# Two graph layers in one pass over a sparse 400 MB matrix: five source bands instead of three, and two tiles to a gather

## The chip, the cores and the metric

One core of a Trainium2 chip. The metric is the device time of one execution in microseconds.

## What is computed

`x` is 10000 x 128, `adj` is 10000 x 10000 in float32, with about two entries per row beside the diagonal.

```
h  = item @ W_item.T + b_item
x1 = layernorm(x + relu(adj @ h + x @ W_user.T + b_user))
d  = sum(adj, axis=1) ** -0.5
out = layernorm(x1 + relu((d[:, None] * adj * d[None, :]) @ x1 @ W1))
```

With y = d * (x1 @ W1) the second layer needs adj @ y. The entries of `adj` are found while it streams in, so that both products become sparse: rows are gathered and multiplied by a small scatter table.

## The kernel before

The 10000 rows are 79 tiles of 128 (the last has 16). A loop of `ITERS` iterations is written out by hand as a software pipeline: in iteration i, tile i is read and folded, tile i-1 has its entries found, tile i-2 gets its list, and so on to y of tile i-6, stored in iteration i-7. Each engine runs its instructions in this order, so one that waits holds up all that stand behind it on its engine.

- **Stream.** SyncE loads each tile of `adj` in four pieces of 1.25 MB into a ring of seven (L383). ScalarE takes the sign of each piece (L786), TensorE folds it with powers of two into one PSUM bank (L581, 20 matmuls per tile), and `find` on VectorE reads up to 16 entries per row out of the bank.
- **Lists.** `offsets` and `entry_fields` (TensorE, L590 to L600) with `row_steps` and `entries` (VectorE) sort a tile's entries into three bands of source rows (tiles 0 to 25, 26 to 51 and 52 to 78), each with 128 places. One place is one SBUF partition: `jall` holds the source row, `rall` the row in the tile, `vall` the value.
- **First layer.** GpSimd issues three gathers of values and three of rows of `item` per tile (`gather_items`, L515, L519). `aggregate`, `project` and the steps behind them give x1 and y, whose scaling `scale_y` is VectorE's (L1065).
- **Second layer.** A chunk is one tile with one band. It needs a gather of 128 rows of y from HBM (`gather_y`, L485), a table made on VectorE (`scatter2`, L1071) and a product on TensorE (L653 or L703). A chunk can run as soon as y of its whole band is stored. Up to four run in each iteration (`EARLY`), 158 in all, each into a PSUM slot of its own, which VectorE adds to `zacc` (`add_chunk`, L1083, L1086). The order is worked out ahead in `early` and `order`.
- **The rest.** After the loop, 79 chunks of the last band are left, one per tile. For each tile TensorE multiplies `zacc` by the identity (L699) and adds the product of the chunk in the same bank (L703); ScalarE applies relu (L859), VectorE adds x1 and takes the moments (L1167 to L1169), ScalarE normalizes four tiles at a time (L853) and SyncE stores them (L413). Here GpSimd does nothing but issue gathers; a ring of eight buffers (`GRING`) lets it run ahead of TensorE.

`count_faults` and the flag decide whether the lists held everything; if not, a dense second version of the whole computation runs.

## Time and profile before

| | us |
|---|---|
| median of 3 runs (lowest, highest) | 1327.88 (1327.19, 1328.35) |
| the profiled execution, its span | 1329.53, 1327.7 |
| busy: TensorE, VectorE, ScalarE, GpSimd | 1056.3, 959.2, 877.8, 737.0 |
| mean granted TensorE clock | 0.771 |
| largest group: sign of a piece (ScalarE, L786) | 721.7 |
| largest group on TensorE: fold (L581) | 510.3 |
| gathers of y on GpSimd (L485), 237 of them | 236.8 |

The span is a sum of two stages with different limits: the stream of `adj`, which ends between 1110 and 1130 us, and what has to follow it. A share of busy time over the whole span mixes the two, so the views below are read stretch by stretch. In a timeline a row may stand for several instructions of one line (xcount), and its duration runs from the first one's start to the last one's end.

### The profile page before, as it was taken

Reading aid. Unit: us, or ns where it says so; the run is one execution under the profiler, and the core shown is the slowest. Engines: PE = TensorE matmul, PEld = TensorE weight load, DVE = VectorE, ACT = ScalarE, POOL = GpSimd, SP = SyncE. Lnnn points to the kernel's source line nnn. Section 1 sums busy time; section 2 is a strip of 40 time slices with the busy share of each in tenths; the row PEclk is TensorE's granted clock in tenths of the full one; section 3 lists DMA queues with packets and bytes.
Section 4 is the critical chain, followed back from the end, with each engine's and each line's share of the span. In section 5 each row is a group of like instructions: output and inputs, shape, how many; then the busy total and the mean of one; then the engine's idle time right before and its main releaser. Section 6 shows DMA issues by size and latency. Waiting matters only on the chain.

```text
span 1327.7 us, 20914 instructions
## 1 busy us (share of the span) xinstructions
PE 1056.3 (80%) x4983; PEld 691.7 (52%) x4983; DVE 959.2 (72%) x5160; ACT 877.8 (66%) x1210; POOL 737.0 (56%) x907
## 2 busy tenths in 40 slices
PE   3778898878888888788778888778778786966785
PEld 1445555555555555455445555445555454645664
DVE  2476766867767767887777777788778877747776
ACT  6677777877777767676776777676677665301555
POOL 1345435344444476665545445666766765477775
PEclk9688767887767777878887678797888988657555
DMA  9999999999999999999999999999999995011232
GB/s 383 405 406 382 387 399 383 386 410 400 408 375 405 409 355 394 374 383 395 401 407 357 389 395 402 362 402 392 355 397 381 388 385 159 21 25 37 81 90 78
DMA packets 111409, 442.89 MB, mean 334 GB/s; under 512 B 24546, under 2 KB 65242, under 8 KB 71284
## 3 DMA queue, kind: packets, MB, share of 16 engines
q1 hardware_dynamic: 66004, 410.46, 77.7%
q0 software_dynamic: 22752, 20.79, 5.4%
q10 hardware_dynamic: 22528, 10.25, 2.8%
q8 instruction: 45, 0.74, 0.2%
q14 instruction: 80, 0.66, 0.1%
HBM read 441.62 MB, written 10.24 MB: 340 GB/s over the span
## 4 chain that ended last, share of the span: by engine, by line
DMA 39%; PE 30%; DVE 12%; issue 10%; ACT 4%; POOL 2%; SPq 1%; ACTq 0%; POOLq 0%; DVEq 0%
DMA arena<-in_adj_dram 37%; PE bank L581 14%; ACT signs L786 3%; PE bank L609 2%; PE bank L600 2%; DMA Gy<-y_scratch,jall 2%; POOL Gy L485 2%; PE bank L633 2%; PE bank L653 2%; PE bank L634 1%; PE bank L627 1%; PE bank L703 1%; PE bank L635 1%; DVE agg L1045 1%; SPq L391 1%
## 5 line engine op out<-in xcount | busy, mean ns | idle before, releaser
L786 ACT ACTIVATE signs<-arena 128x2500 bf16<-128x2500 f32 (+1 forms) x316 | 721.7, 2284 | 159.8 <-DMA arena<-in_adj_dram 154.0
L581 PE MATMUL bank<-signs,pow 128*128 128x500 bf16 (+1 forms) x1580 | 510.3, 466 | 203.4 <-ACT signs L786 202.2
L581 PEld LDWEIGHTS bank<-signs,pow 128*128 128x128 bf16 (+1 forms) x1580 | 157.0, 113 | 424.5 <-ACT signs L786 243.8
L519 POOL DMA_INDIRECT G<-in_L_gnn_item_feat_dram,jall x237 | 237.6, 1002 | 72.3 <-issue 68.6
L485 POOL DMA_INDIRECT Gy<-y_scratch,jall x237 | 236.8, 999 | 72.2 <-issue 68.2
L515 POOL DMA_INDIRECT vraw<-in_adj_dram,vix x237 | 227.6, 960 | 74.1 <-issue 70.8
L509 POOL TENSOR_TENSOR vix<-rel,tile_base 128x3 uint32<-128x3 uint32 x79 | 14.7, 187 | 354.2 <-DVE vall L1030 303.1
L962 DVE COPY fields<-bank 128x19 f32<-128x19 f32 x79 | 14.0, 177 | 131.2 <-PE bank L594 131.1
L600 PEld LDWEIGHTS bank<-fields,steps_m 128*128 128x128 f32 x474 | 97.0, 275 | 22.2 <-issue 11.5
L1045 DVE SCALAR_TENSOR_TENSOR agg<-own,diag,bank 128x129 f32<-128x129 f32 x79 | 27.5, 348 | 102.8 <-PE bank L609 102.8
L842 ACT ACTIVATE sq<-agg 128x2 f32<-128x2 f32 x79 | 15.9, 202 | 127.0 <-DVE agg L1054 126.6
L609 PEld LDWEIGHTS bank<-G,M 128*128 128x128 f32 x474 | 80.4, 232 | 15.1 <-issue 5.6
L600 PE MATMUL bank<-fields,steps_m 128*128 128x20 f32 x474 | 85.4, 315 | 2.3 <-DVE steps_m L963 2.3
L609 PE MATMUL bank<-G,M 128*128 128x129 f32 x474 | 79.7, 314 | 0.0
L805 ACT COPY aggT<-bank 128x128 f32<-128x128 f32 x79 | 20.6, 261 | 82.5 <-PE bank L627 81.5
L1071 DVE TENSOR_SCALAR My<-iota_e,rall,vall 128x128 f32<-128x128 f32 x237 | 73.4, 356 | 0.0
L1035 DVE TENSOR_SCALAR M<-iota_e,rall,vall 128x128 f32<-128x128 f32 x237 | 68.1, 346 | 2.9
L703 PE MATMUL bank<-Gy,My 128*128 128x128 f32 x158 | 54.0, 441 | 20.4 <-DMA Gy<-y_scratch,jall 15.5
L653 PE MATMUL bank<-Gy,My 128*128 128x128 f32 x316 | 56.2, 317 | 14.6 <-issue 9.8
L653 PEld LDWEIGHTS bank<-Gy,My 128*128 128x128 f32 x316 | 51.8, 224 | 25.4 <-issue 13.7
L971 DVE TENSOR_REDUCE low_all<-bank 128x1 f32<-128x500 f32 x79 | 53.0, 671 | 14.9 <-PE bank L581 14.9
L859 ACT ACTIVATE arena<-bank,scales 128x128 f32<-128x128 f32 x79 | 27.3, 360 | 51.8 <-PE bank L703 51.7
(153 smaller groups left out, 1975.2 us busy)
## 6 DMA issues: line engine op xcount, KB each, us to landing
arena<-in_adj_dram SPq DMA_DIRECT2D x312, 1250.0 KB, 18.7
own<-in_L_gnn_item_feat_dram ACTq DMA_DIRECT2D x78, 64.0 KB, 8.0
y_scratch<-arena ACTq DMA_DIRECT2D x78, 64.0 KB
out_dram<-arena SPq DMA_DIRECT2D x19, 256.0 KB
arena<-in_x_dram SPq DMA_DIRECT2D x9, 512.0 KB, 21.7
vraw<-in_adj_dram,vix POOLq DMA_INDIRECT x237
G<-in_L_gnn_item_feat_dram,jall POOLq DMA_INDIRECT x237, 6.1
Gy<-y_scratch,jall POOLq DMA_INDIRECT x237, 5.7
```

The source lines that it names most:

```text
L485: pool.indirect_dma_start(G2[c % GRING][:, :], None, y_dram[0:known, :], bass.IndirectOffsetOnAxis(ap=jall[:, t * CH + q:t * CH + q + 1], ...
L515: pool.indirect_dma_start(vraw[r][:, q:q + 1], None, adj_flat, bass.IndirectOffsetOnAxis(ap=vix[r][:, q:q + 1], axis=0)).then_inc(s_vg[r], 16)
L519: pool.indirect_dma_start(G[r][:, q, 0:D], None, item, bass.IndirectOffsetOnAxis(ap=jall[:, t * CH + q:t * CH + q + 1], axis=0), bounds_ch ...
L581: last = nc.tensor.matmul(psM[t % 2][:, 0:CW], pow2[0:n, blk, :], src[0:n, j * CW:(j + 1) * CW], start=(blk == 0), stop=(blk == NB - 1))
L600: last = nc.tensor.matmul(psF4[:, q, :], steps_m[:, q, :], fields[t % 2][:, :], start=True, stop=True)
L609: last = nc.tensor.matmul(psG, M[t % 2][:, q, :], G[r][:, q, :], start=(q == 0), stop=(q == CH - 1))
L653: nc.tensor.matmul(psL[n], M2[c % MRING][:, :], G2[c % GRING][:, :], start=True, stop=True).then_inc(s_L2, 1)
L703: nc.tensor.matmul(psL2[t % len(psL2)], M2[c % MRING][:, :], G2[c % GRING][:, :], start=False, stop=(c == last_chunk[t])).then_inc(s_L2, 1)
L786: nc.scalar.activation(signs[k % SIGN_RING][0:n, :], piece[k % ADJ_RING][0:n, :], ACT.Sign, accum_out=sgn_all[0:n, t, p:p + 1]).then_inc(s ...
L971: nc.vector.tensor_reduce(low_all[:, t:t + 1], m, AX_X, ALU.min)
L1035: last = nc.vector.tensor_scalar(M[t % 2][:, q, :], iota_e[:, :], rall[:, c:c + 1], vall[:, c:c + 1], ALU.is_equal, ALU.mult)
L1071: nc.vector.tensor_scalar(M2[c % MRING][:, :], iota_e[:, :], rall[:, at:at + 1], vall[:, at:at + 1], ALU.is_equal, ALU.mult).then_inc(s_M2, 1)
```

## The change

The source rows are split in five bands that end at tiles 29, 42, 55, 67 and 79. The first is wide and keeps 128 places. The other four are narrow and get 64 places each, in the lower or upper half of the partitions by the parity of band and tile. Tiles 2k and 2k+1 then share a list of 128 places per narrow band: one gather and one scatter table serve both, and each of the two takes the product of its own half of the partitions. There are 79 + 4 * 40 = 239 chunks instead of 237. `merge` collects the lists of pairs, for eight tiles at a time. A tile's chunks of one iteration are summed in PSUM, and VectorE adds that sum to `zacc` instead of every chunk. Two products on different halves may not write one bank at the same time, so `sum_chunks` and the loop of the rest wait on TensorE's own semaphore between them.

In the rest, the chunks come first and the identity between a lower and an upper half. The tables of the rest (`M2late`) lie in the arena that the stream has left and are built ahead. `scale_y` and the store of y go to ScalarE in iteration i-6, behind the fourth sign. `count_faults` comes after the loop, the flag at tile 12 of the rest. Worked out from the two schedules: 168 chunks run early (158 before), 71 are left for the rest (79 before); of the early ones 24 are issued from iteration 79 on (27 before).

The core of the diff (left out: arrays and semaphores, the planner's helpers, the same step for the lists' other fields, the flag):

```diff
-    BT = (NT // 3, 2 * (NT // 3), NT)
-    THR = (BT[1] * P, BT[0] * P, 0)
-    LAST_TILE = (NT - 1, BT[1] - 1, BT[0] - 1)
...
+    ENDS = (29, 42, 55, 67, NT)
+    NBD = len(ENDS)
+    WIDE = NBD - 1
+    LAST_TILE = tuple(e - 1 for e in reversed(ENDS))
+    THR = tuple(e * P for e in reversed(ENDS[:-1])) + (0,)
+    CAP = (HALFP,) * WIDE + (P,)
+    NP = (NT + 1) // 2
...
+    STAGES = 8
...
+    def half(b, t):
+        if b == WIDE:
+            return slice(0, P)
+        return slice(0, HALFP) if b % 2 == t % 2 else slice(HALFP, P)
...
+        n = MERGE if lo + MERGE < NT - 4 else 2
...
+    def tiles_of(unit):
+        b, n = unit
+        return [n] if b == WIDE else [t for t in (2 * n, 2 * n + 1) if t < NT]
...
+    def place(b, t):
+        return 1 if b == WIDE else 0 if half(b, t).start == 0 else 2
...
+    units = [(WIDE, t) for t in range(NT)] + [(b, k) for b in range(WIDE) for k in range(NP)]
...
+        ready = [u for u in units if u not in order and LAST_TILE[u[0]] <= i - 7
+                 and merges[merge_of[tiles_of(u)[-1]]][1] - 1 <= i - 7]
...
+            if len(now) < EARLY and apart(tiles_now, now + [u]):
+                now.append(u)
...
+    order += number(range(NT), [u for u in units if u not in order])
...
+    rest_of = [in_turn(t, range(NEARLY, len(order))) for t in range(NT)]
...
+        M2late = [after_stream(P) for c in range(NEARLY, len(order))]
...
+                if c - GRING >= NEARLY:
+                    pool.wait_ge(s_rest, last_use(c - GRING) + 1)
+                else:
+                    pool.wait_ge(s_L2, max(c - (GRING - 1), 0))
+                if b == WIDE:
+                    index = jall[:, n * CH + CH - 1:n * CH + CH]
+                else:
+                    pool.wait_ge(s_mrg, merge_of[tiles_of(order[c])[-1]] + 1)
+                    index = jpair[:, b, n:n + 1]
...
+            def product(into, c, t, tables, first, last):
+                if c < NEARLY:
+                    pe.wait_ge(s_M2, c + 1)
+                else:
+                    pe.wait_ge(s_M2late, c - NEARLY + 1)
                 pe.wait_ge(s_G2[c % GRING], 16 * (c // GRING + 1))
-                pe.wait_ge(s_acc, c - n)
-                nc.tensor.matmul(psL[n], M2[c % MRING][:, :], G2[c % GRING][:, :],
-                                 start=True, stop=True).then_inc(s_L2, 1)
+                h = half(order[c][0], t)
+                return nc.tensor.matmul(into, tables[h, :], G2[c % GRING][h, :], start=first, stop=last)
+
+            def sum_chunks(i):
+                pe.wait_ge(s_acc, sums_until[i] - len(early_sums[i]))
+                kind, whole = [None, None], None
+                for (e, n), (t, chunks) in zip(slots(i), early_sums[i]):
+                    for c in chunks:
+                        k = place(order[c][0], t)
+                        if k == 1:
+                            whole = c
+                        elif kind[e] not in (None, k):
+
+                            pe.wait_ge(s_L2, whole + 1)
+                        kind[e] = kind[e] if k == 1 else k
+                        ins = product(psL[e][n], c, t, M2[c % MRING], c == chunks[0], c == chunks[-1])
+                        if early_last_use(i, c) == t:
+                            ins.then_inc(s_L2, 1)
...
+            pe.wait_ge(s_acc, NSUMS)
+            pe.wait_ge(s_mread, NT)
+            pe.wait_ge(s_y, NT)
+            nhalf = 0
+            for t in range(NT):
+                if t in bare:
+                    pe.wait_ge(s_scaled, bare.index(t) + 1)
+                pe.wait_ge(s_u, max(t - (len(psL2) - 1), 0))
+                into = psL2[t % len(psL2)]
+                ahead_of = [c for c in rest_of[t] if place(order[c][0], t) < 2]
+                after = [c for c in rest_of[t] if place(order[c][0], t) == 2]
+                if not ahead_of:
+                    ahead_of, after = after, []
+                for c in ahead_of:
+                    product(into, c, t, M2late[c - NEARLY], c == ahead_of[0], False)
+                ins = nc.tensor.matmul(into, ident[:, :], zacc[:, t, :], start=False, stop=not after)
+                if after:
+                    ins.then_inc(s_half, 1)
+                    nhalf += 1
+                    pe.wait_ge(s_half, nhalf)
+                for c in after:
+                    ins = product(into, c, t, M2late[c - NEARLY], False, c == after[-1])
+                ins.then_inc(s_rest, 1)
...
-                nc.tensor.matmul(psL2[t % len(psL2)], ident[:, :], zacc[:, t, :], start=True, stop=False)
-                for c in (chunk_of[c] for c in rest_of[t]):
-                    pe.wait_ge(s_M2, c + 1)
-                    pe.wait_ge(s_G2[c % GRING], 16 * (c // GRING + 1))
-                    nc.tensor.matmul(psL2[t % len(psL2)], M2[c % MRING][:, :], G2[c % GRING][:, :],
-                                     start=False, stop=(c == last_chunk[t])).then_inc(s_L2, 1)
...
+            def scale_y(t):
+                act.wait_ge(s_W1, t + 1)
+                act.wait_ge(s_x1, t + 1)
+                nc.scalar.activation(zacc[:, t, :], psW, ACT.Copy, scale=scales[:, t, 0:1]).then_inc(s_y, 1)
...
-                if live(i - 7):
-                    store_y(i - 7)
...
+                if live(i - 6):
+                    scale_y(i - 6)
+                    store_y(i - 6)
...
+                for b in range(2):
+                    nc.vector.tensor_tensor(steps_m[:, 0:2, half(b, t)],
+                                            iota_e[:, 0:HALFP].unsqueeze(1).to_broadcast([P, 2, HALFP]),
+                                            psS[:, b:WIDE:2].unsqueeze(2).to_broadcast([P, 2, HALFP]), ALU.is_ge)
+                nc.vector.tensor_tensor(steps_m[:, 2, :], iota_e[:, :], psS[:, WIDE:NBD].to_broadcast([P, P]),
                                         ALU.is_ge).then_inc(s_steps, 1)
...
+                link(nc.vector.tensor_tensor(above[:, :, :], picked[:, :].unsqueeze(1).to_broadcast([P, NBD, SLOTS]),
+                                             thr_tab[:, :].unsqueeze(2).to_broadcast([P, NBD, SLOTS]), ALU.is_gt))
+                nc.vector.tensor_reduce(cs_all[:, t, 1:NS], above[:, :, :], AX_X, ALU.add).then_inc(s_codes, 1)
...
+            def merge(g):
+                lo, hi = merges[g]
+                dve.wait_ge(s_val, hi)
+                dve.wait_ge(s_idx, hi)
+                for e in range(min(2, hi - lo)):
+                    n = (hi - lo - e + 1) // 2
+                    k = slice(lo // 2, lo // 2 + n)
+                    for b in range(2):
+                        h = half(b, e)
+                        for pair, lists in ((jpair, jall), (rpair, rall), (vpair, vall)):
+                            of = lists[h, :].rearrange("p (t q) -> p q t", q=CH)[:, 0:2, lo + e:hi:2]
+                            last = nc.vector.tensor_copy(pair[h, b:WIDE:2, k], of)
+                last.then_inc(s_mrg, 1)
...
+            def add_sums(i):
+                at = sums_until[i] - len(early_sums[i])
+                dve.wait_ge(s_L2, chunks_until[i])
+                for n, ((e, m), (t, chunks)) in enumerate(zip(slots(i), early_sums[i])):
+                    if first_sum[t] == at + n:
+                        dve.wait_ge(s_yst[t % RING], stored(t))
+                        nc.vector.scalar_tensor_tensor(out=zacc[:, t, :], in0=zacc[:, t, :], scalar=diag[:, t:t + 1],
+                                                       in1=psL[e][m], op0=ALU.mult, op1=ALU.add).then_inc(s_acc, 1)
+                    else:
+                        dve.wait_ge(s_acc, sum_of_latest(t, at + n) + 1)
+                        nc.vector.tensor_tensor(zacc[:, t, :], zacc[:, t, :], psL[e][m], ALU.add).then_inc(s_acc, 1)
...
+                if live(i - 3) and i - 2 == merges[merge_of[i - 3]][1]:
+                    merge(merge_of[i - 3])
+                if i > NT:
+                    room = [c for c in range(ahead, len(order)) if last_use(c) <= i - 3][:AHEAD]
+                    build_ahead(ahead + len(room))
+            count_faults()
```

## Rows read from the trace of the kernel before

**Rows 1.** The page's 40 slices of the span: granted clock, DMA share.

```profile
PEclk9688767887767777878887678797888988657555
DMA  9999999999999999999999999999999995011232
```

**Rows 2.** The page's chain that ended last, by engine.

```profile
DMA 39%; PE 30%; DVE 12%; issue 10%; ACT 4%; POOL 2%; SPq 1%; ACTq 0%; POOLq 0%; DVEq 0%
```

**Rows 3.** Timeline of GpSimd after the stream: start, duration, instruction, idle time before it.

```profile
1174.68 0.20 POOL L509 TENSOR_TENSOR vix<-rel,tile_base 128x3 uint32<-128x3 uint32 x1
...
1176.48 0.98 POOL L515 DMA_INDIRECT vraw<-in_adj_dram,vix  x1 [1.33 <-issue]
...
1316.03 1.00 POOL L485 DMA_INDIRECT Gy<-y_scratch,jall  x1 [0.30 <-issue]
```

**Rows 4.** Timeline of TensorE in the rest: start, duration, instruction.

```profile
1217.83 0.80 PE L699 MATMUL bank<-arena,ident 128*128 128x128 f32 x2 [0.83 <-DVE arena L1086]
...
1244.03 0.64 PE L699 MATMUL bank<-arena,ident 128*128 128x128 f32 x2
1244.46 0.67 PE L703 MATMUL bank<-Gy,My 128*128 128x128 f32 x2
...
1318.41 0.77 PE L703 MATMUL bank<-Gy,My 128*128 128x128 f32 x2
```

**Rows 5.** Timeline of TensorE, iterations 81 and 82; L633 has 2 active rows.

```profile
1191.19 0.42 PE L626 MATMUL bank<-ident,agg 128*128 128x128 f32 x1
...
1192.92 0.45 PE L642 MATMUL bank<-ident,arena 128*128 128x128 f32 x1
1193.29 0.79 PE L633 MATMUL bank<-bias,rs 2*128 2x128 f32 x2
1194.02 0.80 PE L634 MATMUL bank<-WuT,xT 128*128 128x128 f32 x2
1194.60 0.63 PE L635 MATMUL bank<-WiT,aggT 128*128 128x128 f32 x2
1195.03 1.50 PE L609 MATMUL bank<-G,M 128*128 128x129 f32 x6
...
1196.75 1.68 PE L653 MATMUL bank<-Gy,My 128*128 128x128 f32 x8
```

**Rows 6.** Timeline of VectorE: the first and last of the fault count, one tile's period.

```profile
1208.51 0.48 DVE L1093 TENSOR_REDUCE arena<-sgn_all 128x79 f32<-128x316 f32 x1
...
1212.44 0.06 DVE L1110 MEMSET bad<- 128x1 f32 x1
...
1223.28 0.32 DVE L1071 TENSOR_SCALAR My<-iota_e,rall,vall 128x128 f32<-128x128 f32 x1
...
1224.26 0.31 DVE L1071 TENSOR_SCALAR My<-iota_e,rall,vall 128x128 f32<-128x128 f32 x1
```

**Rows 7.** Stretches: us, busy by engine (count), granted clock, DMA share, GB/s.

```profile
700.00:1000.00 300.00, 244.34 (x1237) 159.27 (x1235) 229.54 (x1242) 212.03 (x268) 179.82 (x216) 0.82 0.98 383
...
1140.00:1144.00 4.00, 4.00 (x14) 2.15 (x14) 3.58 (x29) 1.86 (x2) 0.34 (x2) 0.50 0.00 0
...
1200.00:1204.00 4.00, 2.80 (x18) 2.21 (x18) 2.93 (x14) 0.47 (x3) 3.09 (x4) 1.00 0.23 64
...
1244.00:1264.00 20.00, 17.59 (x63) 14.09 (x62) 15.88 (x73) 11.81 (x35) 15.13 (x17) 0.50 0.30 86
```

**Rows 8.** Timeline of TensorE in 1140 to 1143: a fold of the 16-row tile.

```profile
1140.69 2.26 PE L581 MATMUL bank<-signs,pow 16*128 16x500 bf16 x5
```

**Rows 9.** Timeline in the stream: one iteration's products and additions, and L633, L634.

```profile
601.79 1.05 PE L653 MATMUL bank<-Gy,My 128*128 128x128 f32 x8
...
604.91 1.11 DVE L1083 SCALAR_TENSOR_TENSOR arena<-arena,diag,bank 128x128 f32<-128x128 f32 x4
...
608.04 0.48 PE L633 MATMUL bank<-bias,rs 2*128 2x128 f32 x2
...
608.46 0.49 PE L634 MATMUL bank<-WuT,xT 128*128 128x128 f32 x2
```

More of the change, by code:

```diff
@@ L1 @@
+import collections
+import itertools
 from contextlib import ExitStack
@@ L19 @@
 CH = 3
+HALFP = P // 2
+MERGE = 8
 RING = 3
@@ L23 @@
 EARLY = 4
-LATE = 4
+LSLOTS = 4
+AHEAD = 6
 GRING = 8
@@ new lines, in place, with number, apart @@
+    def place(b, t):
+        return 1 if b == WIDE else 0 if half(b, t).start == 0 else 2
+    def number(tiles, units):
+        use = {u: max(t for t in tiles if t in tiles_of(u)) for u in units}
+        return sorted(units, key=lambda u: (use[u], place(u[0], use[u]), u[0]))
+    def apart(tiles, units):
+        latest = {}
+        for t in tiles:
+            for b in sorted((u[0] for u in units if t in tiles_of(u)), key=lambda b: place(b, t)):
+                if b == WIDE:
+                    latest = {}
+                elif latest.setdefault(t % 2, place(b, t)) != place(b, t):
+                    return False
+        return True
@@ L69, in gnn_kernel @@
         now = []
-        for q in (2, 1):
-            for t in range(NT):
-                if len(now) < room and (t, q) not in listed_chunks and t <= i - 8 and LAST_TILE[q] <= i - 8:
-                    now.append((t, q))
-                    listed_chunks.add((t, q))
-        early.append(now)
-    early += [[], []]
-    chunk_of, order = {}, []
-    for now in early:
-        for c in now:
-            chunk_of[c] = len(order)
-            order.append(c)
-    NEARLY = len(order)
-    rest_of = []
@@ new lines, in gnn_kernel @@
+        tiles_now = sorted({t for u in now for t in tiles_of(u)})
+        now = number(tiles_now, now)
+        early.append([len(order) + n for n in range(len(now))])
+        order += now
+        early_sums.append([(t, in_turn(t, early[i])) for t in tiles_now])
+    early += [[], []]
+    early_sums += [[], []]
+    NEARLY = len(order)
+    sums_until = list(itertools.accumulate(len(x) for x in early_sums))
+    chunks_until = list(itertools.accumulate(len(x) for x in early))
+    NSUMS = sums_until[-1]
@@ new lines, in gnn_kernel, with slots @@
+    first_sum, last_sum = {}, {}
+    for n, t in enumerate(t for now in early_sums for t, _ in now):
+        first_sum.setdefault(t, n)
+    bare = [t for t in range(NT) if t not in first_sum]
+    order += number(range(NT), [u for u in units if u not in order])
+    assert len(order) == len(units)
+    rest_of = [in_turn(t, range(NEARLY, len(order))) for t in range(NT)]
+    def slots(i):
+        count = [0, 0]
+        out = []
+        for t, _ in early_sums[i]:
+            out.append((t % 2, count[t % 2]))
+            count[t % 2] += 1
+        assert max(count) <= LSLOTS
+        return out
@@ L532, in _ @@
             wait_stored(NT - 1)
-            for c in range(NEARLY, NT * CH):
+            for c in range(NEARLY, len(order)):
                 gather_y(c)
@@ L678, in _ @@
                     fold(i, 3)
-                for n, c in enumerate(chunk_of[c] for c in early[i - 1]):
-                    sum_chunk(c, n)
+                if i >= 1:
+                    sum_chunks(i - 1)
                 if live(i - 1):
@@ L926, in _ @@
             nc.vector.memset(cs_all[:, :, 0], 0.0)
-            for q in range(CH):
-                nc.vector.memset(band_floor[:, q:q + 1], float(THR[q]))
+            for b in range(NBD):
+                nc.vector.memset(thr_tab[:, b:b + 1], float(THR[b]))
+                nc.vector.memset(cap_tab[:, b:b + 1], float(CAP[b]))
+            for e in range(2):
+                for b in range(NBD):
+                    nc.vector.memset(band_floor[e][half(b, e), b // 2:b // 2 + 1], float(THR[b]))
+            nc.vector.tensor_scalar(entry_no[HALFP:P, 0:2], entry_no[HALFP:P, 0:2], float(-HALFP), None, ALU.add)
             for b in range(RING):
@@ new lines, in _, with sum_of_latest, build_ahead @@
+            tile_of_sum = [t for now in early_sums for t, _ in now]
+            def sum_of_latest(t, n):
+                return max(m for m in range(n) if tile_of_sum[m] == t)
+            ahead = NEARLY
+            def build_ahead(upto):
+                nonlocal ahead
+                while ahead < upto:
+                    dve.wait_ge(s_sign[PIECES - 1], NT)
+                    dve.wait_ge(s_diag, NT)
+                    scatter2(ahead, M2late[ahead - NEARLY], s_M2late)
+                    ahead += 1
```

207 lines of the change are left out of this document (99 added, 108 removed).

## The prediction

> **What bounds the kernel now.** I read the page's slices first [rows 1]. The DMA share is 9 in 33 of 40 slices, 0 to 5 after that: a stream bound by transfers up to about 1110 us, and a stage of some 210 us without that limit. The page's chain [rows 2] gives DMA 39% and TensorE 30% of the span, a mean over both, so the timelines of the second stage decide. GpSimd [rows 3] starts the last tile's gathers at 1176.48 and issues the last one at 1316.03, each 1.00 us with 0.30 us of its own issue before it. That is 6 gathers for tile 78, 23 early ones of iterations 80 to 86 and 79 of the rest: 108 in 140.6 us, 1.30 us each, without a gap. From 1176 on gathers set the pace, 1.30 us per tile in the rest. TensorE starts the rest at 1217.83 and ends it at 1318.41 + 0.77 = 1319.2 [rows 4]; the span ends 8.5 us later. In between it needs only two products per tile: from 1244.03 to 1244.46 an identity takes 0.43 us, and it waits in every tile.
>
> **What is removed.** Behind tile 78's six gathers stand 20 early ones and 71 of the rest instead of 23 and 79: 11 x 1.30 = 14.3 us less on GpSimd. If gathers stayed the bound, this would be the whole result. The product per chunk and the addition per chunk that VectorE loses are looked at below.
>
> **What is added in the rest.** In tiles 0 to 23 one half product and the identity, from tile 24 on two half products, the identity and a wait of TensorE on itself between identity and upper half (tile 78 has five; I count it as the others). A half product streams the same 128 columns, so I give it the 0.43 us of a whole one.
>
> To that comes a price for changing the number of active rows. In [rows 5] L642 (128 rows, one instruction, 0.21 us) is followed by L633 (2 rows), L634 and L635 (128 rows): from 1192.92 to L609 at 1195.03 are 2.11 us, where 0.21 + 3 x 0.43 = 1.50 would do without a break. L633 to L634 alone takes 0.73. So two changes cost 0.61, one 0.30 us. No row shows 64 rows; the ends are 0 (treated like 128) and 0.30 (like 2). I take 0.30, as all rows with fewer than 128 come with such a break. The Trainium skill (TensorEngine Tiling (Array Packing), Key Properties) says that changing the tiling mode, not just the tile, drains TensorE; that agrees with these rows and would hold for 64 rows, which no row shows.
>
> Tiles 0 to 23: two products and two changes, 0.86 + 0.60 = 1.46 us. From tile 24: three products 1.29, two changes 0.60, and about 0.1 for the semaphore (an estimate: L633's span ends 0.06 after L634 starts, a wait has to see that end first), 1.99 us. The upper half of one tile and the lower half of the next use different rows and banks and stand next to each other. If they ran side by side, one product would vanish: 1.56 us. No row shows two such products; L634 and L635 follow each other at 0.43 to 0.58. I take the middle, 1.8. In the same section the Trainium skill says that different tiles can execute in parallel, which alone would give 1.56 and the rest 14 us less.
>
> Sum: 24 x 1.46 + 55 x 1.8 = 35 + 99 = 134 us, against 101.4 now. GpSimd's 71 gathers (92 us) fit inside and wait, through the new wait on `s_rest` in front of each gather that reuses a buffer. VectorE's period of 0.98 us per tile with a table [rows 6] fits too, and loses the first 42 tables to `build_ahead`.
>
> **At which clock.** These prices are of the lower level. The granted clock was 0.50 from 1244 to 1264, with identity and product alternating [rows 7]. It was 1.00 from 1200 to 1204, after full-height products without a gap (L609 to L653, [rows 5]). And it was 0.50 from 1140 to 1144 although TensorE was busy 4.00 of 4.00 us, with folds of a 16-row tile [rows 8]. The new rest has more breaks and half of its products at half height, so I take 0.50 (1.2 GHz) throughout.
>
> **Before the rest.** In the stream TensorE was busy 244, VectorE 230 of 300 us, DMA share 0.98 [rows 7]. One iteration has 1.05 us of products and 1.11 of additions [rows 9]. At worst 8 half products and 8 additions stand there, about 1 us more on either, and in 6-product iterations four changes of 0.2 (L633 to L634 takes 0.42 at the upper level, [rows 9]) and two products more, 1.3 us. Both engines have over 2 us free per 13.3 us tile, so transfers hide this; without that cover it is some 25 iterations x 1.1 = 27 us. `merge`'s twelve small copies per eight tiles lie there too, as do the scaling and store on ScalarE, which had 88 of 300 us idle and holds back only the next sign with them. In the drain nothing is hidden. Up to 1176 I add 2 us: four more additions (0.28 each) and slower sums once. From there an iteration's six products need six changes and two more products, 4.1 instead of 2.0 us. Iteration 81 ends with ten gathers, 13.0 us, and 2.4 for the last one to land (the rest's last gather is issued at 1316.03, its product starts at 1318.41, [rows 3, 4]). Four iterations follow: 82 takes 7.2 now, from 1191.19 to 1198.43 [rows 5], and 9.3 then; the others have less beside their products and get 7, 6.5 and 4.8, an estimate, the last with its addition. The rest starts 43 us after the first gather, at 1176.5 + 2 + 43 = 1221.5. `count_faults` (1208.51 to 1212.50, [rows 6]) moves from before the last additions to before VectorE's first tile; ScalarE does not need that until its first normalization.
>
> **Total.** 1221.5 + 134 + 8.5 = 1364 us for the span. The execution shown has 1329.53 with a span of 1327.7 and the median is 1327.88; 1.8 us outside the span and 1.65 for the median cancel. Forecast 1364, 36 us slower (2.7%): the gathers' 14 us are won and TensorE becomes the bound.
>
> **Rivals.**
> - *Gathers stay the bound (faster).* It decides at 1.30 us per tile on TensorE, from tile 24 on. At the upper clock level a product is half as long, a change about 0.2: 0.64 + 0.4 + 0.1 = 1.15 us. Gathers of the rest start 34 to 39 us after 1177.5, when y of tile 78 is stored; 70 x 1.30 later the last one is issued, and from there to the end are 11.7 as now (1316.03 to 1327.7): 1314 to 1319, say 1317. For it: the clock rises after dense products. Against it: 0.50 in 1244 to 1264, and then breaks at every tile.
> - *Half products cost no change, only the wait on itself (slower, less so).* Without the 0.60 a tile has 0.86, then 1.29 + 0.4 (an isolated product of 0.77 against 0.43, [rows 4]) = 1.68: 24 x 0.9 + 55 x 1.65 = 112 us, 1342.
> - *The stream grows too.* If VectorE or TensorE loses its cover in the iterations with eight sums, up to 27 us come on top: 1375 to 1391. Against it: the free time in [rows 7].
> - *It does not do what it says.* A list over 64 or 128 entries would start the dense version, some milliseconds. Counted from the inputs, the fullest narrow list has 60, the fullest wide one 117 entries: 1 in 100.
>
> **How the numbers follow.** The forecast gets 0.54, with 1347 to 1378 (1.56 to 1.99 us per tile, 4 us either way before the rest). Gathers as the bound 0.25, no price for a change 0.14, a longer stream 0.06, the dense version 0.01. 0.2%, about 2.7 us, is what a measurement of this kernel can tell from no change. Nearly all of the second case lies below 1325.2 (0.24); between it and the third a few parts end within 0.2% (0.05); the remainder is slower, 0.71. For 8 in 10 the range runs from 1316, into the faster case, to 1380.
>
> **What would show it.** Right: in the rest TensorE has no idle time, GpSimd's gathers wait on it, the granted clock is near 0.50, an identity between half products starts 0.7 us or more after the product before it, and the rest lasts over 120 us. Wrong: gathers still 1.30 us apart to the end with TensorE waiting on them, or a granted clock near 1.00 there. The stream should end within 5 us of now; if not, its cover was thinner than I read it.

## The result and the profile after

The changed kernel takes 1371.76 us (median of 4 runs, 1369.15 to 1373.82) against 1327.8 us, a ratio of 1.033 (95% interval 1.0312 to 1.0349). The profiled execution has a span of 1369.8 us, 42.1 us more than before.

Three stretches make up the difference. The slices and the chain of the page after are read first:

```profile
PEclk9677777767787769877888777787788775555555
DMA  9999999999999999999999999999999970011222
```

```profile
PE 10%; issue 0%; ACT 0%; DVE 0%; ACTq 0%; DVEq 0%
```

Against [rows 1] the last seven slices are all at a granted clock of 0.5, where before had 0.5 to 0.8. The chain, a mixture of engines in [rows 2], now follows TensorE alone for a tenth of the span, which is the whole rest. GpSimd's timeline gives the end of the stream (start, duration, instruction):

```profile
1183.06 0.20 POOL L601 TENSOR_TENSOR vix<-rel,tile_base 128x3 uint32<-128x3 uint32 x1
...
1183.71 0.98 POOL L607 DMA_INDIRECT vraw<-in_adj_dram,vix  x1 [0.15 <-issue]
```

Tile 78's first gather starts at 1183.71 against 1176.48 [rows 3]. TensorE's timeline after, at the start of the rest, in its middle and at its end (L754: products, L819: identity):

```profile
1234.03 0.77 PE L754 MATMUL bank<-Gy,arena 64*128 64x128 f32 x2 [0.75 <-DVE arena L1235]
1234.72 0.79 PE L819 MATMUL bank<-arena,ident 128*128 128x128 f32 x2
1235.45 0.79 PE L754 MATMUL bank<-Gy,arena 64*128 64x128 f32 x2
1236.17 0.79 PE L819 MATMUL bank<-arena,ident 128*128 128x128 f32 x2
...
1300.06 0.87 PE L754 MATMUL bank<-Gy,arena 64*128 64x128 f32 x4
1300.85 0.79 PE L819 MATMUL bank<-arena,ident 128*128 128x128 f32 x2
1301.70 0.87 PE L754 MATMUL bank<-Gy,arena 64*128 64x128 f32 x4
...
1360.30 1.22 PE L754 MATMUL bank<-Gy,arena 64*128 64x128 f32 x4
```

The first tiles alternate between 64 and 128 rows every 0.72 us, so a tile takes 1.45 us (1234.72 to 1236.17, and so on). From tile 24 on, four instructions of L754 take 0.87 us: that is two products, the upper half of one tile and the lower half of the next, in little more than the 0.79 us that the first tiles show for one. A tile takes 1.64 us (1300.06 to 1301.70). The rest lasts from 1234.03 to 1360.30 + 1.22 = 1361.5, which is 127.5 us; in [rows 4] it was 101.4.

| stretch | before | after | difference |
|---|---|---|---|
| start to tile 78's first gather | 1176.5 | 1183.7 | +7.2 |
| from there to the rest | 41.3 | 50.3 | +9.0 |
| rest | 101.4 | 127.5 | +26.1 |
| behind it | 8.5 | 8.3 | -0.2 |

The stretches after (us, busy of TensorE, its weight load, VectorE, ScalarE, GpSimd; granted clock, DMA share, GB/s), to be read beside [rows 7], and GpSimd's costliest group from 1234 to 1362 with its idle time:

```profile
1190.00:1230.00 40.00, 32.10 (x103) 21.58 (x103) 20.16 (x84) 4.36 (x18) 24.23 (x25) 0.50 0.12 31
1230.00:1260.00 30.00, 29.14 (x85) 20.11 (x84) 20.38 (x84) 11.11 (x32) 13.05 (x13) 0.50 0.13 35
1260.00:1300.00 40.00, 38.97 (x138) 26.25 (x136) 20.66 (x88) 19.12 (x56) 19.96 (x21) 0.50 0.23 65
1300.00:1360.00 60.00, 57.94 (x220) 39.49 (x220) 38.15 (x158) 27.69 (x81) 34.93 (x35) 0.50 0.23 63
```

```profile
L577 POOL DMA_INDIRECT Gy<-y_scratch,jpair x66 | 66.0, 1000 | 58.3 <-PE bank L754 29.2 <-PE bank L819 20.5 <-issue 8.5
```

TensorE is busy 97% of the time at 0.50, and the gathers wait 49.7 us for it. The bound has moved from GpSimd to TensorE.

### The profile page after: what moved, and what is told of

It is laid out like the page before. It is cut to its first block and busy times, and to the rows that moved or that the text cites. A ratio compares the mean times of both kernels' runs of the same rounds, so it can differ in the third digit from the quotient of the medians.

```text
span 1369.8 us, 22206 instructions
## 1 busy us (share of the span) xinstructions
PE 1148.6 (84%) x5299; PEld 728.5 (53%) x5299; DVE 1011.1 (74%) x5286; ACT 893.7 (65%) x1289; POOL 742.7 (54%) x912
## 5 line engine op out<-in xcount | busy, mean ns | idle before, releaser
L673 PE MATMUL bank<-signs,pow 128*128 128x500 bf16 (+1 forms) x1580 | 525.1, 477 | 162.2 <-ACT signs L912 161.5
L577 POOL DMA_INDIRECT Gy<-y_scratch,jpair x160 | 160.2, 1001 | 92.7 <-issue 37.8
L692 PEld LDWEIGHTS bank<-fields,steps_m 128*128 128x128 f32 x474 | 102.7, 290 | 24.2 <-issue 14.1
L577 POOL DMA_INDIRECT Gy<-y_scratch,jall x79 | 79.0, 999 | 35.8 <-issue 26.3
L692 PE MATMUL bank<-fields,steps_m 128*128 128x22 f32 x474 | 90.6, 330 | 1.7 <-DVE steps_m L1104 1.7
L1099 DVE COPY fields<-bank 128x21 f32<-128x21 f32 x79 | 14.1, 179 | 104.8 <-PE bank L686 100.1
L754 PE MATMUL bank<-Gy,My 64*128 64x128 f32 (+1 forms) x516 | 77.5, 328 | 13.1 <-DMA Gy<-y_scratch,jpair 9.4
L991 ACT ACTIVATE arena<-bank,scales 128x128 f32<-128x128 f32 x79 | 28.7, 364 | 79.8 <-PE bank L754 49.8
L754 PEld LDWEIGHTS bank<-Gy,My 64*128 64x128 f32 (+1 forms) x516 | 58.5, 210 | 39.3 <-issue 26.0
L754 PE MATMUL bank<-Gy,arena 64*128 64x128 f32 x274 | 69.0, 491 | 3.9 <-DVE arena L1235 0.7
L926 ACT ACTIVATE arena<-bank,scales 128x128 f32<-128x128 f32 x79 | 28.3, 358 | 66.2 <-PE bank L744 66.2
```

Source lines behind the costliest of these rows:

```text
L577: pool.indirect_dma_start(G2[c % GRING][:, :], None, y_dram[0:known, :], bass.IndirectOffsetOnAxis(ap=index, axis=0), bounds_check=known - ...
L673: last = nc.tensor.matmul(psM[t % 2][:, 0:CW], pow2[0:n, blk, :], src[0:n, j * CW:(j + 1) * CW], start=(blk == 0), stop=(blk == NB - 1))
L692: last = nc.tensor.matmul(psF4[:, q, :], steps_m[:, q, :], fields[t % 2][:, :], start=True, stop=True)
L754: return nc.tensor.matmul(into, tables[h, :], G2[c % GRING][h, :], start=first, stop=last)
L926: nc.scalar.activation(zacc[:, t, :], psW, ACT.Copy, scale=scales[:, t, 0:1]).then_inc(s_y, 1)
L991: nc.scalar.activation(zacc[:, t, :], psL2[t % len(psL2)], ACT.Relu, scale=scales[:, t, 0:1]).then_inc(s_u, 1)
```

## The experiments

Times are medians with the lowest and highest run; the three positions are those of the profiled execution of each kernel. "X" is the start of tile 78's first gather.

| kernel | us | ratio (95%) | X | X to the rest | rest |
|---|---|---|---|---|---|
| before | 1327.1 to 1328.1 | 1 | 1176.5 | 41.3 | 101.4 |
| after | 1371.76 (1369.2 to 1373.8) | 1.031 to 1.035 | 1183.7 | 50.3 | 127.5 |
| half_identity | 1349.33 (1344.6 to 1352.6) | 1.013 to 1.020 | 1187.4 | 45.1 | 103.8 |
| no_identity | 1345.82 (1343.4 to 1347.0) | 1.011 to 1.015 | 1190.3 | 45.1 | 99.7 |
| full_rest | 1341.15 (1333.5 to 1348.8) | 1.008 to 1.014 | 1183.0 | 45.5 | 99.6 |
| full_rest_wait | 1348.42 (1337.7 to 1353.4) | 1.008 to 1.017 | 1191.3 | 50.1 | 101.8 |
| full_drain | 1342.30 (1337.5 to 1345.7) | 1.008 to 1.015 | 1183.9 | 45.2 | 99.9 |
| full_deep | 1339.43 (1337.0 to 1349.4) | 1.007 to 1.011 | 1194.4 | 50.3 | 94.1 |
| whole_early | 1362.00 (1359.1 to 1369.6) | 1.022 to 1.030 | 1182.7 | 43.4 | 127.5 |
| few_adds | 1369.10 (1367.9 to 1369.3) | 1.029 to 1.032 | 1181.2 | 50.1 | 127.5 |
| lean_early | 1361.13 (1351.7 to 1368.7) | 1.019 to 1.027 | 1187.6 | 43.5 | 127.5 |
| y_vector | 1379.97 (1375.8 to 1381.7) | 1.036 to 1.041 | 1191.2 | 50.2 | 127.5 |
| fill_stream | 1364.11 (1363.4 to 1367.1) | 1.027 to 1.030 | 1175.4 | 50.3 | 127.5 |
| before_y_scalar | 1328.22 (1326.7 to 1333.4) | 0.9995 to 1.002 | 1174.9 | 41.3 | 101.5 |

One caution for X: after, full_rest, full_rest_wait, no_identity, half_identity, full_drain and full_deep issue the same instructions up to the last tiles of the stream, and X lies between 1183.0 and 1194.4. A difference of a few us in X between two profiles says nothing by itself. The rest, in contrast, is 127.5 us in each kernel that leaves it alone.

### The rest: the third product, the wait, or the change of rows

**half_identity** keeps the number of products, the wait and the height of the halves, and takes the change away: the identity takes 64 rows too, and so leaves half of the earlier sums out.

```diff
-                ins = nc.tensor.matmul(into, ident[:, :], zacc[:, t, :], start=False, stop=not after)
+                h = half(order[ahead_of[-1]][0], t)
+                ins = nc.tensor.matmul(into, ident[h, :], zacc[h, t, :], start=False, stop=not after)
```

> The identity's product of the rest takes only the 64 rows of the half product ahead of it, so half of the earlier sums are left out of the result. A tile keeps its number of products and TensorE its wait on itself; only the changes of rows are gone. Theory (the changes are what costs): 0.43 us between products at the half clock, the gathers or VectorE set the pace, a rest of 98 to 106 us and 1339 to 1350 us in all. Rival (the third product costs, with or without a change): a rest of 120 us or more and 1363 us or more.

The rest took 103.8 us, the time was 1349.33. TensorE's timeline in its rest (L754: products, L820: the halved identity) and the stretch around it:

```profile
1290.54 0.87 PE L754 MATMUL bank<-Gy,arena 64*128 64x128 f32 x4
1291.21 0.63 PE L820 MATMUL bank<-arena,ident 64*128 64x128 f32 x2
1291.90 0.87 PE L754 MATMUL bank<-Gy,arena 64*128 64x128 f32 x4
1292.56 0.63 PE L820 MATMUL bank<-arena,ident 64*128 64x128 f32 x2
1293.25 0.87 PE L754 MATMUL bank<-Gy,arena 64*128 64x128 f32 x4
```

```profile
1260.00:1300.00 40.00, 38.29 (x178) 29.46 (x176) 25.64 (x113) 23.35 (x70) 26.94 (x27) 0.50 0.28 80
```

At the same granted clock, 0.50, with the same products, a tile takes 1.355 us (1290.54 to 1293.25 for two) in place of 1.64. The two changes of a tile from 24 on cost 0.29 us together, and the rest lost 23.7 us. The rival, that the third product costs with or without a change, falls. Nor is an identity of 64 rows shorter in itself: it takes 0.63 us here, and one of 128 rows at the same clock takes 0.63 in full_rest below (1228.98).

**no_identity** leaves the product out altogether.

```diff
-                ins = nc.tensor.matmul(into, ident[:, :], zacc[:, t, :], start=False, stop=not after)
```

> The rest leaves the identity's product out, so the sums made earlier are missing in the result, and TensorE has only half products there: no change of rows, one product less, the wait on itself kept. Theory (the changes of rows are what makes a tile of the rest 1.45 to 1.65 us): gathers at 1.30 us set the pace, a rest of 95 to 103 us and 1338 to 1348 us in all. Rival (half-height products at the half clock with the wait between them are slow in themselves): a tile stays above 1.45 us and the time above 1357 us.

The rest took 99.7 us, within the theory's range. TensorE's timeline:

```profile
1280.71 9.79 PE L754 MATMUL bank<-Gy,arena 64*128 64x128 f32 x32 [0.43 <-DMA Gy<-y_scratch,jpair]
...
1290.65 5.14 PE L754 MATMUL bank<-Gy,arena 64*128 64x128 f32 x16 [0.16 <-DMA Gy<-y_scratch,jpair]
```

Sixteen products, eight tiles, take 9.94 us, 1.24 us per tile, after which TensorE waits for a gather: there, gathers set the pace again.

**full_rest** computes everything, with no half product in the rest. A table of 256 columns holds the rows of both tiles, and each tile takes its 128 columns.

```diff
+                if c >= NEARLY:
+                    at = P if place(order[c][0], t) == 2 else 0
+                    return nc.tensor.matmul(into, tables[:, at:at + P], G2[c % GRING][:, :], start=first, stop=last)
...
-                if after:
-                    ins.then_inc(s_half, 1)
-                    nhalf += 1
-                    pe.wait_ge(s_half, nhalf)
```

> The rest's products are made at full height: the table of a pair's chunk has 256 columns and each tile takes its 128, so no product of the rest has 64 rows, TensorE does not wait for itself, and the number of products stays at 3 a tile with the identity's. Theory (the rest is long because of the changes of rows and the wait): three products of 0.43 us, 79 tiles at about 1.3 us, so a rest of some 103 us in place of 127 us, and 1345 to 1350 us in all, or, if it falls behind the gathers, 1335 to 1345 us. Rival (the third product itself at the half clock, or a conflict elsewhere, holds the rest): it stays above 120 us and the time within 5 us of 1372 us.

1341.15 us, in the range given for a rest that falls behind the gathers. TensorE's timeline at its start and two stretches:

```profile
1228.42 0.77 PE L757 MATMUL bank<-Gy,arena 128*128 128x128 f32 x2 [0.75 <-DVE arena L1242]
1228.98 0.63 PE L824 MATMUL bank<-arena,ident 128*128 128x128 f32 x2
1229.40 0.63 PE L757 MATMUL bank<-Gy,arena 128*128 128x128 f32 x2
```

```profile
1190.00:1230.00 40.00, 30.67 (x118) 21.60 (x118) 24.36 (x90) 4.65 (x18) 26.71 (x27) 0.63 0.13 34
...
1260.00:1300.00 40.00, 26.22 (x200) 24.50 (x201) 28.85 (x128) 24.24 (x78) 30.74 (x31) 0.96 0.31 90
```

A product and an identity are 0.42 us apart in place of 0.72, and the granted clock rises to 0.96, although TensorE is busy only 26 of 40 us.

**full_rest_wait** is full_rest with the wait back:

```diff
+                if after:
+                    ins.then_inc(s_half, 1)
+                    nhalf += 1
+                    pe.wait_ge(s_half, nhalf)
```

> As the run with the rest at full height, but TensorE still waits for its own product ahead of a tile's last one. It prices the wait alone. Theory (changes of rows are what costs, the wait costs the rest of a product that is on its way, about 0.3 us on 55 tiles at most): between the time of the run without the wait and 16 us more, so 1345 to 1365 us. Rival (the wait costs nothing, since the product behind it would have waited for its weights anyway): within 2 us of the run without it.

The rest took 101.8 us, 2.2 more than without the wait. The times (1348.42 against 1341.15) overlap in their ranges, and the profiled execution lost 8.3 us in X and 4.6 on the way to the rest, where it has no edit. So between full-height products, with TensorE waiting for others anyway, the wait costs about 2 us of the rest. Its price at the half clock without slack is read from half_identity instead. From the identity to the pair that waits for it are 0.69 us (1291.21 to 1291.90) where products without a wait follow each other at 0.43, so 0.26 us. The pair itself takes 0.67 to the next identity, where one product would take 0.43 and two in a row 0.86. How much of these 0.24 us belongs to starting again behind the wait, and how much to two halves side by side, was not parted.

### The gathers

**full_deep** gives the rest's gathers 16 buffers, in the arena that the stream has left.

```diff
+DRING = 16
...
+        for c in range(len(order)):
+            b = c % GRING if c < NEARLY else (GRING + c - NEARLY) % DRING
```

> The rest at full height, with 16 buffers for the rest's gathers in place of 8 (the eight new ones where the stream's tiles were) and eight tables per iteration built ahead in place of six; everything is computed. Theory (with TensorE's products cheap, the rest is held by gathers that wait for a buffer, 14.5 us in the run with the rest at full height): gathers at 1.30 us through the rest, 1325 to 1334 us in all, level with the kernel before or a little slower, since the stream's 7 us and the drain's 4 us stay lost. Rival (VectorE and ScalarE hold the rest): 1338 to 1344 us as without the buffers.

The time, 1339.43 us, is the rival's, the rest's 94.1 us more the theory's (71 gathers at 1.30 are 92). In the profiled execution the drain took 50.3 us where full_rest's took 45.5, with the same instructions, and the 5.5 us of the rest are gone again: from X to the end 1347.7 - 1194.4 = 153.3 us, in full_rest 1336.1 - 1183.0 = 153.1. What TensorE waited for in full_rest is in the view of its line of products (idle time in us, times):

```profile
  ACT arena L992: 16.7, 10
  DVE arena L1234: 12.4, 13
  DMA Gy<-y_scratch,jpair: 6.6, 4
```

Relu on ScalarE (which frees a bank) and the tables on VectorE held it longer than gathers did. In full_deep the same view has relu alone, 29.1 us in 17 waits, and next to nothing for gathers or tables. More buffers alone do not bring the 14 us back.

### The drain

**whole_early** lets every product before the rest take all 128 rows.

```diff
-                h = half(order[c][0], t)
+                h = half(order[c][0], t) if c >= NEARLY else slice(0, P)
```

> Every product of stream and drain takes all 128 rows of its table and its gather, so none of them changes the number of rows; each tile then gets its neighbour's half of the list as well, which is not the sum that the reference asks for. The rest stays as it is. Theory (in the stream only VectorE's additions cost, in the drain the changes of rows do): tile 78's first gather stays within 2 us of 1183.7, the rest starts 41 to 46 us behind it in place of 50, and the time is 1363 to 1369 us. Rival for the stream (changes of rows there): 1176 to 1179 us for that gather and 1353 to 1361 us in all. Rival for the drain (something else holds it): the rest starts 49 to 51 us behind that gather.

From X to the rest 43.4 us in place of 50.3, the rest unchanged, X within the caution above: the theory's values for the drain; the time, 1362.00, lies just below its range. The stretch from 1190 to 1230:

```profile
1190.00:1230.00 40.00, 29.89 (x120) 22.43 (x120) 24.46 (x100) 4.61 (x17) 28.04 (x29) 0.67 0.14 36
```

The granted clock is 0.67 there, 0.50 in the changed kernel, so this run alone can't part the changes of rows from the clock. The others can. The stretch from X to the rest, in the changed kernel, in half_identity, whose edit lies behind it, and in lean_early, whose early products all take 128 rows:

```profile
1183.71:1234.03 50.32, 40.06 (x128) 26.51 (x128) 23.13 (x93) 4.71 (x19) 30.89 (x31) 0.50 0.11 27
```

```profile
1187.39:1232.52 45.13, 34.34 (x128) 23.14 (x128) 23.02 (x93) 4.72 (x19) 30.68 (x31) 0.61 0.12 30
```

```profile
1187.59:1231.07 43.48, 31.80 (x127) 23.61 (x128) 23.29 (x93) 4.71 (x19) 30.92 (x31) 0.62 0.12 31
```

The first two have the same instructions of TensorE in this stretch, and the second has some 10 us at 1.00 in it (1211 to 1221). So do full_rest and no_identity, with 45.5 and 45.1 us. full_deep, few_adds, y_vector and fill_stream are at 0.50 throughout like the changed kernel, and need 50.1 to 50.3; full_rest_wait, with about 3 us at 1.00, needs 50.1. So those 10 us at 1.00 go with some 5 us of the drain, and the changes of rows cost some 2 us at a like clock (45.1 against 43.5). Why the clock rose in some of these kernels and not in others was not found.

**full_drain** is full_rest with the last 24 early chunks at full height.

```diff
+                if c >= FULLFROM:
+                    at = P if place(order[c][0], t) == 2 else 0
```

> The rest at full height as in the run before, and the 24 chunks of the last seven iterations as well, with tables of 256 columns where the stream's tiles were; everything is computed. Theory (the 50 us from tile 78's first gather to the rest are changes of rows too): 40 to 45 us from that gather to the rest and 1326 to 1337 us in all, with less spread than the run with the rest alone. Rival (gathers, not products, hold the drain): 45 to 50 us and 1339 to 1346 us, as with the rest alone.

1342.30 us, 45.2 us from X to the rest, as in full_rest, and its granted clock, 0.61, is that of full_rest and half_identity in this stretch too. The numbers are the rival's, but what holds the drain at some 45 us was not isolated.

### The stream

**y_vector** undoes the move of `scale_y` and its store.

```diff
-                if live(i - 6):
-                    scale_y(i - 6)
-                    store_y(i - 6)
...
+                if live(i - 6):
+                    scale_y(i - 6)
```

(The first part stood on ScalarE, the second on VectorE; the store returns to iteration i-7.)

> The scaling of y goes back to VectorE and its store to its old place, all else as in the changed kernel. Theory (ScalarE's scaling, in order ahead of the next tile's first sign, is why the stream ended 7 us later): tile 78's first gather starts at about 1177 us again and the time is 1364 to 1367 us. Rival (the eight additions on VectorE and the halved products are): VectorE gets 79 operations more, the stream ends no earlier, and the time is 1370 to 1385 us.

1379.97 us, 8.2 slower, with no run inside the range of the changed kernel. My theory of ScalarE's scaling falls. That the move helps is not shown: drain and rest are those of the changed kernel, so nearly the whole loss is X, and X at 1191.2 lies inside the range that kernels with the same stream show.

**before_y_scalar** makes only this move in the kernel before, to ScalarE behind the fourth sign:

```diff
+                if live(i - 6):
+                    scale_y(i - 6)
+                    store_y(i - 6)
...
-                if live(i - 6):
-                    scale_y(i - 6)
```

> The kernel before, with nothing changed but the scaling of y, which ScalarE does behind the fourth sign, and the store behind it. Theory (ScalarE's scaling lengthens the stream): tile 78's first gather starts 5 to 7 us later and the time is 1333 to 1336 us. Rival (it needs the additions and half products beside it): within 1.5 us of 1328 us, or a little faster, since VectorE does less.

1328.22 us, no difference.

**few_adds** makes additions five to eight one column wide.

```diff
+                    w = slice(0, 1) if n >= 4 else slice(0, D)
...
-                        nc.vector.tensor_tensor(zacc[:, t, :], zacc[:, t, :], psL[e][m], ALU.add).then_inc(s_acc, 1)
+                        nc.vector.tensor_tensor(zacc[:, t, w], zacc[:, t, w], psL[e][m][:, w], ALU.add).then_inc(s_acc, 1)
```

> In the 15 iterations with eight sums the additions five to eight take 1 of the 128 columns; the other 127 columns of these chunks are left out of the result. Waits, products and gathers stay. Theory (VectorE's additions are what the stream lacks cover for, as the run with the scaling back on VectorE says): tile 78's first gather starts at 1175 to 1179 us in place of 1183.7, and the time is 1363 to 1368 us. Rival (TensorE's half products and their changes of rows lengthen the stream): it stays at 1182 to 1185, and the time at 1370 to 1374 us.

1369.10 us, 2.7 us less, with X at 1181.2: between the two cases, nearer to the rival, and not more than X moves by itself.

**lean_early** joins few_adds and whole_early:

```diff
+                    w = slice(0, 1) if n >= 4 else slice(0, D)
...
+                h = half(order[c][0], t) if c >= NEARLY else slice(0, P)
```

> Both edits to the early sums at once: in the iterations with eight sums the additions five to eight take 1 of 128 columns (the other columns of these chunks are left out), and every product before the rest takes all 128 rows (so each tile gets its neighbour's half of the list as well). Waits, gathers and the rest stay. Theory (additions and changes of rows each lengthen the stream a little, and together make up the 7 us): tile 78's first gather at 1174 to 1178 us, the rest 41 to 44 us behind it, 1350 to 1357 us in all. Rival (neither is the cause; the stream's end moves between runs, or the scaling on ScalarE and the gathers of pairs hold it): that gather at 1181 us or later, 1358 to 1364 us in all.

1361.13 us with a range of 17 us: inconclusive. Neither additions nor changes of rows were shown to explain X.

**fill_stream** came from comparing stretches. Tiles 55 to 60, from the start of the fourth sign of tile 54 to that of tile 60, took 86.4 us before and 94.5 after, although iterations 57 to 60 have no early product after and some before. ScalarE's timelines, before, then after, then fill_stream:

```profile
781.30 2.30 ACT L786 ACTIVATE signs<-arena 128x2500 bf16<-128x2500 f32 x1
...
867.74 2.29 ACT L786 ACTIVATE signs<-arena 128x2500 bf16<-128x2500 f32 x1 [1.17 <-DMA arena<-in_adj_dram]
```

```profile
778.91 2.28 ACT L912 ACTIVATE signs<-arena 128x2500 bf16<-128x2500 f32 x1
...
873.38 2.30 ACT L912 ACTIVATE signs<-arena 128x2500 bf16<-128x2500 f32 x1
```

```profile
778.94 2.28 ACT L914 ACTIVATE signs<-arena 128x2500 bf16<-128x2500 f32 x1
...
862.92 2.28 ACT L914 ACTIVATE signs<-arena 128x2500 bf16<-128x2500 f32 x1
```

The edit gives TensorE useless full-height products wherever an iteration from tile 45 on has fewer than eight:

```diff
-                pe.wait_ge(s_sign[p], t + 1)
                 if p == 0:
                     pe.wait_ge(s_mread, max(t - 1, 0))
+                    for m in range(8 - sum(len(c) for _, c in early_sums[t - 1]) if t >= 45 else 0):
+                        nc.tensor.matmul(psM[t % 2][:, 0:D], ident[:, :], W1sb[:, :], start=True, stop=True)
+                pe.wait_ge(s_sign[p], t + 1)
```

> From tile 45 on TensorE makes up to eight full-height products ahead of a tile's first fold, so many that early products and these are eight in each iteration; they write into the bank that the fold then starts anew, and nothing else changes. Theory (in the iterations with few or no early products TensorE runs the folds at a low granted clock, 0.71 to 0.77 from 810 to 870 us against 0.77 to 0.96 in the kernel before, and that lengthens the loop from sign to fold to VectorE to the next sign): a higher granted clock there, tiles 54 to 60 at 13.5 to 15 us in place of 15.8, tile 78's first gather at 1176 to 1180 us and 1363 to 1368 us in all. Rival (TensorE is simply full): the extra 1.7 to 3.4 us of an iteration add to its length, the gather comes at 1186 us or later and the time is 1374 us or more.

Added work made it faster: 1364.11 us, all four runs below all four of the changed kernel, X at 1175.35, and tiles 55 to 60 in 84.0 us. Three stretches, after, fill_stream and before (columns as above):

```profile
780.00:810.00 30.00, 25.47 (x118) 16.42 (x118) 22.82 (x115) 20.06 (x29) 21.98 (x26) 0.72 0.98 382
810.00:840.00 30.00, 25.46 (x128) 16.33 (x126) 22.90 (x120) 19.32 (x25) 13.17 (x17) 0.77 0.98 368
840.00:870.00 30.00, 23.51 (x101) 14.83 (x101) 23.71 (x136) 18.91 (x26) 12.54 (x16) 0.71 0.91 361
```

```profile
780.00:810.00 30.00, 26.79 (x156) 17.91 (x154) 24.73 (x129) 22.22 (x31) 22.49 (x26) 0.89 1.02 401
810.00:840.00 30.00, 26.27 (x138) 17.55 (x137) 23.11 (x121) 20.43 (x28) 12.54 (x16) 0.77 1.02 393
840.00:870.00 30.00, 26.71 (x176) 19.35 (x177) 26.89 (x150) 24.02 (x34) 16.80 (x22) 1.00 0.94 372
```

```profile
780.00:810.00 30.00, 25.76 (x120) 16.33 (x120) 25.00 (x145) 23.04 (x31) 14.86 (x20) 0.75 1.00 397
810.00:840.00 30.00, 22.26 (x130) 14.68 (x129) 22.78 (x127) 22.02 (x29) 16.04 (x20) 0.96 0.96 366
840.00:870.00 30.00, 23.16 (x113) 14.88 (x110) 20.41 (x113) 20.36 (x25) 19.11 (x24) 0.77 0.99 392
```

From 840 to 870 the changed kernel runs 101 instructions of TensorE in 23.5 busy us at 0.71, fill_stream 176 in 26.7 at 1.00, with more done by VectorE and ScalarE in the same time. From 810 to 840 the clock is 0.77 in both, so the gain is not spread evenly; over the whole stream it is 8 us. Tiles 55 to 60 tell this from the scatter of X: the eleven other kernels with the change take 90.9 to 94.5 us for them at a granted clock of 0.73 to 0.76, fill_stream 84.0 at 0.88, and the two without the change 86.4 and 86.6 at 0.82 and 0.92. So that the products help is measured; that they do it through the clock rests on these rows, which go together, and on no run that sets the clock by itself. No kernel with the full-height rest and the filled stream was run; 1341 less 8, some 1333, is an estimate, and no version here beats the kernel before.

## Why the prediction came out as it did

- **Gathers -14.3 us, and TensorE as the bound instead.** Right. 97 gathers follow X in place of 108, and none of the gain arrives: they wait 49.7 us for TensorE.
- **Tiles 0 to 23, 1.46 us with a change at 0.30.** Right: 1.45 measured (1.446 with a third digit), a change (1.446 - 0.86) / 2 = 0.29. A row with 2 active rows [rows 5] gave the price for 64.
- **From tile 24 on, 1.8 us.** Too much; 1.64 measured. The open question was whether two halves run side by side; they do, in the four-instruction rows of 0.87 us. The Trainium skill (TensorEngine Tiling (Array Packing), Key Properties) says that different tiles can execute in parallel, and these rows agree. I took the middle of 1.56 and 1.99 where the lower end was nearly right (and 1.56 would have made the rest 55 x 0.24 = 13 us shorter, not 14). Its terms were shared out wrongly, too: the pair takes 0.67 us where I had 0.86 in a row or 0.43 side by side, the wait 0.26 where I had 0.1, and the two changes add 0.29 beside the wait, where I had 0.60. That a change and the wait coincide in part is my reading of this and was not tested. The rest came to 127.5 us, not 134.
- **Granted clock 0.50 throughout the rest.** Right, in every row from 1230 to 1360.
- **From X to the rest 43 us.** This step failed: 50.3. I added up products and changes for four iterations, but took the iterations' other work at the lengths of before, where the clock was 1.00 from 1200 to 1204 [rows 7]. The changed kernel has 0.50 over the whole stretch, so everything on TensorE there is slower; kernels with the same drain and some 10 us at 1.00 needed 45.1 to 45.5. The sum was short besides: at 0.30 and 0.43, six changes and two products are 2.7 us, where it adds 2.1.
- **The stream hidden, X +2 us.** This step failed: X came 7.2 us later, just outside "within 5 us". The mean busy shares in [rows 7] told of over 2 us free per tile and hid that the work passes from ScalarE to TensorE to VectorE and back in turn, as I now read it. The page shows the lost cover in what ScalarE's signs waited on `adj` (the last two figures: all idle time, and of it for the DMA), before and after:

```profile
L786 ACT ACTIVATE signs<-arena 128x2500 bf16<-128x2500 f32 (+1 forms) x316 | 721.7, 2284 | 159.8 <-DMA arena<-in_adj_dram 154.0
```

```profile
L912 ACT ACTIVATE signs<-arena 128x2500 bf16<-128x2500 f32 (+1 forms) x316 | 720.5, 2280 | 55.1 <-DMA arena<-in_adj_dram 54.7
```

  The lost cover is not the loss by itself: in fill_stream that wait is as short, 53.5 us, and X is back at 1175.4. Without that cover the length of tiles 55 to 60 shows in X, and there a lower granted clock goes with a longer time (fill_stream, 7.7 us); whether VectorE's time counts too, y_vector and few_adds do not show. My rival for a longer stream named the iterations with eight sums; few_adds gave 2.7 us, while 56 of the 88 products with which fill_stream won 7.7 us lie in iterations without any early product.
- **ScalarE's scaling costs nothing.** No run shows a cost: undoing it made the changed kernel no faster, and alone it made no difference in the kernel before.
- **The total.** 1364 forecast and 1371.8 measured: the terms off by +5.2 (X), +7.3 (drain) and -6.5 (rest) partly cancel, so that the total came this close is in part luck. The last 2 us lie outside the span, where the forecast had them cancel.
- **The rivals.** Even without half products the gathers did not set the end at 1317: full_rest stays at 1341: the stream and the drain are longer, and relu and tables are next in line. That a change costs nothing is excluded by half_identity.

## What to carry to other kernels

Here, halving the rows of a product saved no time by itself, and switching between half and full height cost TensorE 0.29 us each time at the half clock (half of that beside a wait): group products of one height, or pad to full height, before sharing a gather between tiles. An engine whose work shrinks can become slower, as the granted clock of TensorE in tiles 55 to 60 suggests: look at the granted clock of the stretches that lose work, not only of those that gain it. When one bound falls, name the next two from the idle times on the critical engine; here a 14 us saving on GpSimd met TensorE, and behind it ScalarE and VectorE.

## What was not expected of the hardware

- With half-height products TensorE's granted clock stayed at 0.50 (1.2 GHz) although it was busy 57.94 of 60 us, and in half_identity 38.29 of 40 us with no 128-row product among them; with full-height products, busy 26.22 of 40 us, it was 0.96. Height is not the whole of it: the kernel before, with none but full-height products in its rest, was at 0.50 from 1244 to 1264, busy 17.59 of 20 us [rows 7].
- Eighty-eight useless products of TensorE made the kernel 7.7 us faster; what the rows show beside it is a higher granted clock where many of them stand (1.00 for 0.71 from 840 to 870).
- The drain took 45.1 to 45.5 or 50.1 to 50.3 us in kernels with the same work in it, by whether about 10 us of it had a granted clock of 1.00.
- The end of the stream moves by up to 11 us between kernels with the same instructions in it (X at 1183.0 to 1194.4); why was not found.
